# Weights spread by two masked copies, and cross attention normalised before its transposes

### What does this kernel compute?

```python
x = x + xattn(layernorm(x), ctx_512, ...)   # 16 heads, 257 keys
x = x + attn(layernorm(x), ...)             # 32 heads, 8 kv heads, 32 keys, causal
x = x + ffn(layernorm(x), ...)              # 256 -> 1024 -> 256, silu gate

# cross, after folding of the weights:
scores = q_r @ k_r.T                        # (b, h, 32, 257)
attn   = softmax(scores)
ctx_c  = attn @ kv_r                        # kv_r: (257, 64), shared by the heads
# self:
scores = where(causal, q @ k.T / 8, -big)   # (h, 32, 32) per sequence
out    = softmax(scores) @ v
```

### Which lines change?

Self: the transposed weights go from PSUM to `bd` in two multiplies by a 0/1 column (`EVEN`) over all 128 partitions, instead of four copies over 32 partitions each; the multiply writes the zeros as well, so `bd` is no longer cleared. GpSimd multiplies a step's weights by their reciprocal sums at the start of the next step, and no longer in the step itself.

Cross: ScalarE multiplies the weights by the reciprocal sums (one value per partition) before TensorE transposes them. GpSimd's widened copy of the reciprocals, its transpose on TensorE and the copy out of PSUM are gone, and VectorE copies the context where it multiplied it. In odd steps that make queries, VectorE takes the reciprocals between the products of its two chunks.

```diff
@@ GpSimd, cross step
-                    wait_alone(pool, ri_ready, n + 1, pool_tick)
-                    nc.gpsimd.tensor_copy(rwide[:, p % 4].rearrange("p (e d) -> p e d", e=2),
-                                          rinv[:, i].unsqueeze(2).to_broadcast([P, 2, 64])).then_inc(rwide_ready, 1)
+                    pool.wait_ge(ri_ready, n + 1)
@@ GpSimd, before the self stage
-            nc.gpsimd.memset(bd, 0.0)
@@ GpSimd, self step
-                scores = sm[:, r % 4].rearrange("p (g t) -> p g t", g=8)
+                scores, before = (sm[:, k % 4].rearrange("p (g t) -> p g t", g=8) for k in (r, r + 3))
+
+                def weigh(n):
+
+                    pool.wait_ge(srcp_ready, n - 1)
+                    nc.gpsimd.tensor_tensor(before, before, srcp[:, 1 - i].unsqueeze(2).to_broadcast([P, 8, 32]),
+                                            ALU.mult).then_inc(sweights_ready, 1)
+
+                if alive(r, 3, cur, prev):
+                    weigh(n - 1)
                 if alive(r, 2, cur, prev):
 
                     pool.wait_ge(smax_ready, n - 1)
                     nc.gpsimd.tensor_tensor(scores, scores, smax[:, i].unsqueeze(2).to_broadcast([P, 8, 32]),
                                             ALU.subtract).then_inc(sshifted, 1)
-                if cur and g:
-                    add()
-                if alive(r, 2, cur, prev):
-
-                    pool.wait_ge(srcp_ready, n - 1)
-                    nc.gpsimd.tensor_tensor(scores, scores, srcp[:, i].unsqueeze(2).to_broadcast([P, 8, 32]),
-                                            ALU.mult).then_inc(sweights_ready, 1)
-                if cur and not g:
+                if cur:
                     add()
@@ ScalarE, cross step
+                if (p and has_a) or (not p and has_prev):
+
+                    act.wait_ge(ri_ready, n)
+                    for e in range(2):
+                        last = nc.scalar.mul(at[:, 1 - i, e, 0:LC * P], at[:, 1 - i, e, 0:LC * P], rinv[:, 1 - i, e:e + 1])
+                    last.then_inc(normed, 1)
                 if has_a:
 
                     act.wait_ge(mx_ready, n + 1)
...
-                if (p >= 2 and has_a) or (p < 2 and has_prev):
-
-                    act.wait_ge(av_done, n - 1)
-                    at_least(act, cx_evac, n - 3)
-                    nc.scalar.copy(rsp[:, i], RB).then_inc(rb_evac, 1)
@@ ScalarE, self step, spread_weights
-                        if r == 4 and not prev:
-                            act.wait_ge(bd_zero, 1)
...
-                        for b in range(BT):
-                            dst = bd[32 * b:32 * b + 32, 1 - g].rearrange("p k (c b s) -> p k c b s", c=2, b=2)[:, :, :, b % 2]
-                            last = nc.scalar.copy(dst, TRS[32 * b:32 * b + 32].rearrange("p (k c s) -> p k c s", k=4, c=2))
+                        for k in range(2):
+                            dst = bd[:, 1 - g].rearrange("p k (c b s) -> p k c b s", c=2, b=2)[:, :, :, k]
+                            last = nc.scalar.mul(dst, TRS.rearrange("p (k c s) -> p k c s", k=4, c=2), EVEN[:, k:k + 1])
                         last.then_inc(bd_act, 1)
@@ TensorE, cross step
-                    pe.wait_ge(exp_done, 2 * n)
+                    pe.wait_ge(normed, n)
                     at_least(pe, tr_evac, n - 1)
...
-                    pe.wait_ge(rwide_ready, n - 1)
                     at_least(pe, cx_evac, n - 2)
-                    nc.tensor.transpose(RB, rwide[:, (p + 6) % 4], ident)
@@ VectorE, cross step
-                    dve.wait_ge(rb_evac, m - 1)
-                    nc.vector.tensor_tensor(dst, CX.rearrange("p (g s) -> p g s", g=4),
-                                            rsp[:, i].rearrange("p (g s) -> p g s", g=4), ALU.mult).then_inc(cx_evac, 1)
+                    nc.vector.tensor_copy(dst, CX.rearrange("p (g s) -> p g s", g=4)).then_inc(cx_evac, 1)
...
                         if c == 1:
                             last.then_inc(rope_first, 1)
+                            if has_a:
+                                reciprocals()
...
-                if has_a and p:
+                if has_a and p and not (i and has_q):
                     reciprocals()
```

More of the change, by code:

```diff
@@ L177, in perceiver @@
         gl = carve(D)
-        rwide = carve(4, P)
         assert top[0] <= raw0 + 2 * PAIR
@@ L184, in perceiver @@
         xq = place(ARENA + 7184, 2, 2, 2 * BT, P)
-        rsp = place(ARENA + 11280, 2, P)
         m1 = place(ARENA + 11536, 2, CH * FT)
@@ L253, in perceiver @@
         CX = ps[:, 7, 0:P]
-        RB = ps[:, 7, P:2 * P]
         def LNT(bank):
@@ L317, in perceiver @@
         ri_ready = sem("ri_ready")
-        rwide_ready = sem("rwide_ready")
-        rb_evac = sem("rb_evac")
+        normed = sem("normed")
         tr_done = sem("tr_done")
```

### Where does the old version spend its time?

The page is one execution under the profiler, slowest core; times in us unless marked ns, Lnnn a source line. Parts: engine busy times, 40 slices in busy tenths (PEclk is TensorE's granted clock), DMA queues, the critical chain, the costliest instruction groups (busy, mean ns, idle before and its releaser), DMA issues.

```text
span 1129.6 us, 27544 instructions
## 1 busy us (share of the span) xinstructions
PE 1058.6 (94%) x9641; PEld 874.8 (77%) x9641; DVE 845.6 (75%) x2160; ACT 576.4 (51%) x1621; POOL 634.0 (56%) x986
## 2 busy tenths in 40 slices
PE   5989999999999999999987799999999999799998
PEld 4766777777777777777556688888888888699998
DVE  5666778877777788777664888888888788666674
ACT  3334455555454555454553667676767677622221
POOL 0227677767776776776863855455545456422221
PEclk9899999999999999999988999999999999999999
DMA  8312121211212211112413000000000000000000
GB/s 329 136 47 72 52 60 43 60 47 45 60 46 60 60 44 54 51 46 60 134 59 124 28 1 2 1 2 2 2 2 2 1 2 1 1 11 18 11 19 19
DMA packets 28517, 51.24 MB, mean 45 GB/s; under 512 B 3432, under 2 KB 17384, under 8 KB 26728
## 3 DMA queue, kind: packets, MB, share of 16 engines
q1 hardware_dynamic: 28392, 49.61, 14.0%
HBM read 46.45 MB, written 3.15 MB: 44 GB/s over the span
## 4 chain that ended last, share of the span: by engine, by line
PE 70%; DVE 10%; issue 8%; ACT 8%; POOL 3%; DMA 0%; ACTq 0%; DVEq 0%; POOLq 0%
PE ps L977 13%; PE ps L979 11%; PE ps L978 11%; PE ps L1009 6%; PE ps L1074 6%; PE ps L1043 5%; PE ps L1054 5%; PE ps L1097 4%; ACT words L912 3%; POOL words L713 2%; DVE words L1574 1%; PE ps L1196 1%; PE ps L990 1%; PE ps L1062 1%; PE ps L1223 1%
## 5 line engine op out<-in xcount | busy, mean ns | idle before, releaser
L977 PE MATMUL ps<-rounded 128*128 128x256 f32 x1376 | 416.9, 303 | 11.3 <-ACT words L936 4.9
L979 PE MATMUL ps<-rounded 128*128 128x256 f32 x1376 | 392.7, 285 | 0.0
L978 PE MATMUL ps<-rounded 128*128 128x256 f32 x1376 | 392.2, 285 | 0.0
L977 PEld LDWEIGHTS ps<-rounded 128*128 128x128 f32 x1376 | 260.9, 190 | 68.9 <-issue 57.7
L979 PEld LDWEIGHTS ps<-rounded 128*128 128x128 f32 x1376 | 262.2, 191 | 1.4
L978 PEld LDWEIGHTS ps<-rounded 128*128 128x128 f32 x1376 | 262.1, 191 | 1.3
L626 POOL TENSOR_TENSOR words<-words 128x256 f32<-128x256 f32 (+1 forms) x128 | 128.7, 1005 | 166.9 <-DVE words L1453 166.9
L800 ACT ACTIVATE words<-ps,words 128x257 f32<-128x257 f32 x256 | 119.4, 472 | 155.2 <-DVE words L1431 114.5
L912 ACT COPY words<-ps 32x256 f32<-32x256 f32 x256 | 93.1, 364 | 58.1 <-issue 53.3
L806 ACT COPY words<-ps 128x512 f32<-128x512 f32 x128 | 75.0, 586 | 68.4 <-PE ps L1054 68.4
L1431 DVE TENSOR_REDUCE words<-ps 128x2 f32<-128x514 f32 x128 | 87.6, 684 | 22.9 <-PE ps L1009 21.2
(11 more groups left out here) (127 smaller groups left out, 1954.1 us busy)
## 6 DMA issues: line engine op xcount, KB each, us to landing
words<-in_kvT SPq DMA_DIRECT2D x64, 257.0 KB, 2.6
words<-in_pairs SPq DMA_DIRECT2D x8, 1024.0 KB, 6.2
words<-in_kvn SPq DMA_DIRECT2D x64, 128.0 KB, 2.4
words<-in_x SPq DMA_DIRECT2D x2, 1024.0 KB, 9.8
words<-in_qS SPq DMA_DIRECT2D x1, 2048.0 KB, 7.6
words<-in_gu SPq DMA_DIRECT2D x2, 1024.0 KB, 9.5
words<-in_oS SPq DMA_DIRECT2D x1, 2048.0 KB, 7.6
out<-words SPq DMA_DIRECT2D x8, 256.0 KB, 2.1
```

Source lines behind the costliest of these rows:

```text
L977: nc.tensor.matmul(o, wh, xh, start=first and j == 0, stop=False)
L978: nc.tensor.matmul(o, wh, xl, start=False, stop=False)
L979: ins = nc.tensor.matmul(o, wl, xh, start=False, stop=last and j == n - 1)
```

### How long did it take before?

| | before |
|---|---|
| median of 3 runs | 1130.66 us (1127.69 to 1130.92) |
| profiled execution, its own time | 1131.34 us |
| its span in the trace | 1129.6 us |
| PE busy | 1058.6 us (94%) |
| DVE busy | 845.6 us (75%) |
| POOL busy | 634.0 us (56%) |
| ACT busy | 576.4 us (51%) |
| 150 to 600 us (cross): PE, DVE, ACT, POOL busy | 439.0, 341.6, 232.9, 324.0 of 450 us |
| 700 to 1000 us (self): PE, DVE, ACT, POOL busy | 277.2, 240.0, 200.2, 158.5 of 300 us |

### Did it help?

Faster: a run takes 2.3% less time than it did.

The changed kernel takes 1102.74 us (median of 4 runs, 1100.50 to 1105.41) against 1129.18 us before in the same comparison (1127.45 to 1130.92). The ratio is 0.9767, 95% interval 0.9735 to 0.9799: 26.4 us faster, with 22.7 to 29.9 us in the interval. The profiled execution of the changed kernel took 1104.1 us.

A forecast was written before the change was run, and what follows sets the result against it. TensorE was taken to bound both stages by busy share, but in the self stage to be held by a loop through all four engines. 1130.7 - 16 (self) - 1 (cross) = about 1114 us, range 1104 to 1125 us.

The forecast's parts named there:

- both terms of the sum: Self stage 16 us faster over 32 pairs of steps, and cross stage 1 us faster.
- The self stage is a loop that the spread is on: Self stage: a loop through all four engines holds TensorE, 11.14 us a pair of steps, the four spreading copies on it.
- That takes about 0.5 us off the chain of each pair: Self stage: two masked multiplies (0.9 to 1.0 us) replace four copies (1.46 us); 32 pairs give 16 us.
- A masked multiply costs about what its neighbour from SBUF costs: Self-stage spread: ScalarE's multiply over 128x256 from SBUF costs 0.512 us, so two new ones cost 0.9 to 1.0 us.
- Putting off the weight product moves nothing: Self stage: weight product put off to the next step moves nothing in odd steps and costs slack that even steps have.
- I expect almost none of it: Cross stage: of up to 18 us from one transpose less a step, 1 us comes, as queries become the wait.
- the way to the other side: Cross stage: late ScalarE multiplies delay transposes and exponentials, 0.2 us a step, +26 us, about 1140 us; chance of slower 0.06.

### Why was the prediction right on the direction, and wrong on the size?

The prediction was 1114 us with a range of 1104 to 1125 us; 1102.7 us came. The main cause of the 26.4 us is the shorter spread in the self stage (the spread is ScalarE's copy of the transposed weights from PSUM into the block pattern): with the two masked multiplies alone, in place of the four copies and with all else as before, the kernel took 1106.5 us against 1130.1 us, a ratio of 0.9806 (0.9775 to 0.9837) or 21.9 us. The rest is the cross stage: its part alone gave 5.3 us. Forecast were 16 us and 1 us, so both terms of the sum were too small.

- **The self stage is a loop that the spread is on: right.** TensorE had idle time there, and took back what ScalarE gave. From 640 to 900 us it was busy for 243.3 us before and 256.8 us after. The transition from the cross to the self stage and the part behind the self stage kept their lengths.

- **"That takes about 0.5 us off the chain of each pair": wrong, and one of the two steps that failed.** The prediction put one spread on the chain of each pair of steps, and took 0.5 us off it. The runs show 0.72 us a pair: a tile of eight steps fell from 45.1 to 42.3 us. A spread fell from 1.49 to 0.84 us, 0.65 us, and two of them are on the loop. The odd one holds the next step's transposes, which write the columns of PSUM that it reads: masked multiplies in odd steps alone took the interval from scores to scores around these transposes from 6.68 to 6.04 us, and the kernel from 1130.9 to 1122.6 us. The even one, by the timeline, holds the exponential behind it on ScalarE, and the copy of the values behind that: with masked multiplies in even steps too that interval came to 5.63 us, and the ones with values products fell from 6.24 to 5.85 us. With the path as it was read, one spread a pair, but its true size of 0.65 us, the sum would have had 20.8 us for the self stage, close to what came. That would have been luck: shortening the odd spreads alone gave 8.7 us, and only both together 21.9 us. The error in the path came from a row that named the wrong releaser. In the chain of the kernel before:

```profile
784.31 0.59 POOL words L728
784.89 0.46 issue
785.36 0.42 PE ps L1196 x2
```

  L728 is GpSimd's weight product and L1196 the transposes; 0.46 us between them is put down to nothing. Cut to an eighth of its size, the product left the time where it was (ratio 0.9994, 0.9976 to 1.0012). The timeline of the kernel before shows an odd spread that ends at 785.25 us, 0.08 us before the transposes are issued at 785.33 (start us, us, what, and the idle time before):

```profile
783.77 1.48 ACT L912 COPY words<-ps 32x256 f32<-32x256 f32 x4
...
785.33 0.20 PEld L1196 LDWEIGHTS ps<-words 128*128 128x128 f32 x2 [0.84 <-POOL words L728]
```

  The start of the even spread hangs on the PSUM bank as well. The scores, the transposes and the spread's source share PSUM bank 2, and the kernel makes the spread wait until VectorE has read the scores (`smasked`), though these are other columns. In the even steps of tiles 1 to 6 before the change, the spread starts 0.08 us after that read has ended and 1.16 us or more after the transposes have (in the pair above: transposes until 785.77 us, the read until 786.85, the spread from 786.93). The Trainium skill, in "PSUM — Partial Sum Buffer", section "PSUM bank collisions raise a hardware error", says that PSUM must be guarded by bank and group of 32 partitions (by bank is its simple version), not by address. No run here has such a collision, and none has the guard taken away; the traces show what it costs in time.

- **Why not the full 1.3 us of two spreads.** In the timeline of the kernel before, the shifted scores were ready at 788.00 us and the exponential ran at 788.45, behind the even spread: 0.45 us to be had.

```profile
786.93 1.49 ACT L912 COPY words<-ps 32x256 f32<-32x256 f32 x4 [1.68 <-issue]
...
787.38 0.62 POOL L721 TENSOR_TENSOR words<-words 128x256 f32<-128x256 f32 x1 [2.50 <-DVE words L1566]
...
788.45 0.42 ACT L919 ACTIVATE words<-words 128x256 f32<-128x256 f32 x1
```

  After the change ScalarE waits for the shift instead. TensorE's wait before the transposes was 0.67 us, and with that gone the transposes come straight behind the query products. The timeline after (start us, us, what):

```profile
760.63 0.84 ACT L906 ACTIVATE words<-ps,words 128x256 f32<-128x256 f32 x2 [2.46 <-issue]
...
761.08 0.61 POOL L723 TENSOR_TENSOR words<-words 128x256 f32<-128x256 f32 x1 [1.91 <-DVE words L1558]
...
761.73 0.42 ACT L913 ACTIVATE words<-words 128x256 f32<-128x256 f32 x1 [0.26 <-POOL words L723]
```

- **A masked multiply costs about what its neighbour from SBUF costs: right.** 474 ns from PSUM in the self stage, 509 ns from SBUF in the cross stage; the row of the kernel before said 512. The Trainium skill, "ScalarE: Activation LUTs", section "Rules for kernel authors", gives about 0.3 us plus 0.83 ns an element where the bias is given per partition (here the scale is), so 0.51 us is an estimate by that page for 256 elements; the trace agrees with 509 ns.

- **Putting off the weight product moves nothing: right.** With the product put off and nothing else changed the kernel took 1130.6 us against 1130.1 us, ratio 1.0004 (0.9989 to 1.0019).

- **"I expect almost none of it" for the cross stage: half wrong, and the other step that failed.** The prediction let the cross stage move by -4 to +4 us and took -1, because GpSimd's sum of the rotated queries would become the wait. It fell by 7.0 us by the two traces, and by 5.3 us with the cross-stage part of the change alone. One transpose less gave TensorE 0.11 us a step, not 0.14, and the odd steps keep all of it (3.40 to 3.29 us). The even steps keep next to nothing (3.55 to 3.54 us), and for the reason given: GpSimd's sum of the rotated queries. What failed is the size of the delay. The sum had 0.18 us to spare, and the reciprocal put in front of VectorE's last products was charged against it at its full length of about 0.16 us, which leaves 0.02 us a pair. It overlaps its neighbours: from the last product of one chunk to the first of the next it is 0.45 us before and 0.53 us after, so it delays VectorE's products, and with them the sum, by 0.08 us. That leaves 0.10 us a pair, beside the 0.11 us that a pair gained. VectorE's timeline after, in an odd cross step:

```profile
404.74 0.42 DVE L1443 TENSOR_TENSOR words<-ps,words 64x256 f32<-64x256 f32 x1
405.19 0.17 DVE L1378 RECIPROCAL words<-words 128x2 f32<-128x2 f32 x1
405.27 0.40 DVE L1439 TENSOR_TENSOR words<-ps,words 128x256 f32<-128x256 f32 x1
```

  And VectorE's same stretch before:

```profile
403.87 0.42 DVE L1453 TENSOR_TENSOR words<-ps,words 64x256 f32<-64x256 f32 x1
404.32 0.42 DVE L1449 TENSOR_TENSOR words<-ps,words 128x256 f32<-128x256 f32 x1
```

  In step 4 after, the sum ends 2.47 us behind the scores (median) and the query product that needs it is issued at 2.53, where before it was issued at 2.48 with the sum done at 2.31. With the sum of the changed kernel halved the step fell from 3.54 to 3.44 us.

- **ScalarE's multiplies coming late, the way to the other side: it happened only where no query products stand in front of the transposes.** From 100 to 532 us no wait of TensorE for them shows. In the last two tiles, which make no new queries, it waited 11.1 us in 15 places, all but 1.5 us of it from 540 us on (us in total, times, longest; after):

```profile
PE ps L1048 <- ACT words L793: 9.6, 13, 1.6
```

  The same stretch of the kernel before, where the transposes wait for the copy of the step before:

```profile
PE ps L1054 <- ACT words L806: 6.2, 10, 0.8
```

  Those two tiles took 53.7 us after and 51.3 us before, by the scores, with a mean granted clock of 0.90 and 0.93. The kernel with the cross-stage part of the change alone had 0.93 there, the clock of the kernel before, and took 52.1 us. So 0.9 us of the 2.4 us comes at an equal clock, and the rest goes with the lower clock of the one execution that was profiled.

### What carries over to other kernels?

When a chain of waits names a releaser but leaves some tenths of a microsecond between its end and the start of what it should have released, list every semaphore that the waiting instruction names, with the count that it waits for, and look which of their owners ended just before. Here the named product was not the one whose count was needed; what was waited for was the reader of the PSUM columns to be written, and it put a second copy of the same operation on the loop. Before pricing a shorter operation, count how often it stands on the loop of one period, not how often the chain prints it. A short operation put into a busy queue costs the added distance between the starts of its neighbours, which can be half its own length.

### What did the runs show of the hardware?

- Four ScalarE copies of 32 partitions x 256 from PSUM take 0.364 us each, 1.49 us together; two multiplies of 128 partitions x 256 by a per-partition operand take 0.474 us each, 0.84 us together. The partitions cost nothing in these rows: in the cross stage of the kernel before, a ScalarE copy of 128 partitions x 256 from PSUM took 0.375 us (L793), where one of 32 partitions x 256 took 0.364 us (L912). So work on four groups of 32 rows was cheaper done twice over all rows with a mask.
- A reciprocal of 128x2 on VectorE, 0.15 to 0.17 us in its row, added 0.08 us between two products.
- The self stage settles to the same intervals within 0.03 us in its tiles 2 to 6, in every kernel run here, so a change of 0.1 us in one step can be read from one trace, where the runs of one kernel lie up to 8 us apart.
